# One block of S per chunk prepared in the first layer of a four-layer graph network

## The edit

Block 4 of every chunk joins the stored ones: layer 0 cuts it (VectorE), takes Ln and Exp (ScalarE), does the Newton step (VectorE), then Square and Exp (ScalarE), and ScalarE's queue stores it. Layer 3 loads five blocks per chunk and prepares three. In layer 0 the row sums are split: ScalarE copies block 0 into `rowacc`, which now lies in PSUM; VectorE adds blocks 1, 4, 6 and 7; GpSimd adds 2, 3 and 5 into `total` and does the folds. The degree products come after block 1 instead of ahead of block 0, the transpose after block 5 instead of 4, and ScalarE normalises. The step called residual (degrees to variance) stands before the Newton step on VectorE. Neighbouring work on VectorE and GpSimd has no semaphore between it other than for data.

```diff
-FRESH = (0, 2, 4, 6)
-STORED = (1, 3, 5, 7)
+FRESH = (0, 2, 6)
+STORED = (1, 3, 5, 7, 4)
+EARLY = 4
...
-    return STORED[:3] + FRESH + STORED[3:] if c == 0 else tuple(range(NBLK))
+    return (1, 3, 5, 4, 0, 2, 6, 7) if c == 0 else tuple(range(NBLK))
...
-        rowacc = work[:, 0:BW]
+        total = work[:, BW:2 * BW]
...
+        rowacc = ps[:, 4:8, :].rearrange("p a q -> p (a q)")
+        kr_e, ky_e = kr[:, KEPT - 1, :], ky[:, KEPT - 1, :]
...
+            def summed(c, b):
+                if b in (2, 3, 5):
+                    sp.wait_ge(l0_sum_g, 2 * c + (2 if b == 5 else 1))
+                elif b == 0:
+                    sp.wait_ge(l0_copied, c + 1)
+                else:
+                    sp.wait_ge(l0_sum, 4 * c + {1: 1, 4: 2, 6: 3, 7: 4}[b])
+                if b == EARLY:
+                    sp.wait_ge(e_cut, c + 1)
+            for k in range(RING, NCH * NBLK + RING):
+                sp.wait_ge(l0_mult, k - RING + 1)
+                summed((k - RING) // NBLK, (k - RING) % NBLK)
+                load(adjT, k // NBLK % NCH, k % NBLK)
...
+            for c in range(NCH):
+                block_loaded(pool, 0, c, 2)
+                block_loaded(pool, 0, c, 3)
+                if c > 0:
+                    pool.wait_ge(l0_fold, c)
+                add(total, flat(2), flat(3), ALU.add).then_inc(l0_sum_g, 1)
+                block_loaded(pool, 0, c, 5)
+                pool.wait_ge(l0_sum_g, 2 * c + 1)
+                add(total, total, flat(1), ALU.add).then_inc(l0_sum_g, 1)
+                pool.wait_ge(l0_sum, 4 * (c + 1))
+                add(total[:, 0:2 * CH], total[:, 0:2 * CH], total[:, 2 * CH:4 * CH], ALU.add).then_inc(l0_half, 1)
+                pool.wait_ge(l0_half, c + 1)
+                if c > 0:
+                    pool.wait_ge(l0_deg, c)
+                add(rows[:, :], total[:, 0:CH], total[:, CH:2 * CH], ALU.add).then_inc(l0_fold, 1)
...
-                    if tail and b == 0:
-                        l0_degree(c - 1)
                     block_loaded(pe, 0, c, b)
                     if tail and b == 0:
                         pe.wait_ge(l0_acc_taken, c)
@@ -456,7 +481,9 @@
                         setup()
                     if tail and b == 0:
                         l0_project(c - 1)
-                    if tail and b == 4:
+                    if tail and b == 1:
+                        l0_degree(c - 1)
+                    if tail and b == 5:
                         l0_transpose(c - 1, first_tail)
...
+            def l0_copy(c):
+                block_loaded(act, 0, c, 0)
+                if c > 0:
+                    act.wait_ge(l0_sum, 4 * c)
+                fn(rowacc, ring[:, 0, :, :].rearrange("p t q -> p (t q)"), ACT.Copy).then_inc(l0_copied, 1)
...
+                fn(bank[3], bank[0], ACT.Copy, scale=bc[:, R_AL:R_AL + 1]).then_inc(l0_acc_taken, 1)
+            def l0_rstd_seed(c):
+                act.wait_ge(l0_var, c + 1)
+                o.step(fn(lg[:, :], l0_ve, ACT.Ln))
+                o.settle()
+                o.step(fn(y0[:, :], lg[:, :], ACT.Exp, scale=-0.5))
+                o.settle()
+                fn(n1[:, :], y0[:, :], ACT.Square).then_inc(l0_seed, 1)
+            def l0_normalise(c):
+                act.wait_ge(l0_rstd, c + 1)
+                for t in range(TPC):
+                    last = fn(xb[:, c * CH + t * P:c * CH + (t + 1) * P], pre[:, t * P:(t + 1) * P], ACT.Identity,
+                              scale=rs[:, t:t + 1], bias=nm[:, t:t + 1])
+                last.then_inc(l0_norm, 1)
+            def early_seed(c):
+                act.wait_ge(e_cut, c + 1)
+                if c > 0:
+                    act.wait_ge(e_out, 16 * c)
+                o.step(fn(ky_e, kr_e, ACT.Ln, bias=tinyc))
+                o.settle()
+                fn(ky_e, ky_e, ACT.Exp, scale=-1.0).then_inc(e_seed, 1)
+            def early_sense(c):
+                act.wait_ge(e_inv, c + 1)
+                o.step(fn(ky_e, ky_e, ACT.Square, bias=rmu))
+                o.settle()
+                fn(ky_e, ky_e, ACT.Exp, scale=nk).then_inc(e_s, 1)
+            def early_store(c):
+                act.wait_ge(e_s, c + 1)
+                act.dma_start(s_dram[c * NS + STORED.index(EARLY)], ky_e).then_inc(e_out, 16)
...
-            l0_take(0, first=True)
-            rstd_seed(0, l0_var, l0_seed)
-            l0_keep_xt(0)
-            with act.Fori(1, NCH - 1) as c:
-                o.enter(c, 1, 1)
-                l0_take(c)
-                rstd_seed(c, l0_var, l0_seed)
-                l0_keep_xt(c)
-            o.leave(NCH - 2)
+            early_seed(0)
+            for c in range(1, NCH):
+                l0_take(c - 1, first=c == 1)
+                l0_copy(c)
+                l0_rstd_seed(c - 1)
+                l0_normalise(c - 1)
+                early_sense(c - 1)
+                early_store(c - 1)
+                l0_keep_xt(c - 1)
+                early_seed(c)
...
             l0_take(NCH - 1)
             kept_seed(0, 0, fresh=True)
-            rstd_seed(NCH - 1, l0_var, l0_seed)
+            early_sense(NCH - 1)
+            early_store(NCH - 1)
+            l0_rstd_seed(NCH - 1)
+            l0_normalise(NCH - 1)
             kept_seed(0, 1, fresh=True)
             l0_keep_xt(NCH - 1)
             kept_sense(0, 0)
             kept_seed(0, 2, fresh=True)
             kept_store(0, 0)
             kept_sense(0, 1)
+            act.wait_ge(e_out, 16 * NCH)
             kept_seed(0, 3, fresh=True)
             kept_store(0, 1)
             l1_chunk(1, first_tail=True)
...
+            def l0_scale(c):
+                dve.wait_ge(l0_seed, c + 1)
+                then(v.scalar_tensor_tensor(out=l0_n2, in0=n1[:, :], scalar=-0.5, in1=l0_ve,
+                                            op0=ALU.mult, op1=ALU.mult))
+                then(v.scalar_tensor_tensor(out=rs[:, :], in0=l0_n2, scalar=1.5, in1=y0[:, :],
+                                            op0=ALU.add, op1=ALU.mult))
+                v.scalar_tensor_tensor(out=nm[:, :], in0=l0_mv[:, :, 0], scalar=-1.0, in1=rs[:, :],
+                                       op0=ALU.mult, op1=ALU.mult).then_inc(l0_rstd, 1)
+            def l0_add(c, b, k):
+                block_loaded(dve, 0, c, b)
+                if k == 1:
+                    dve.wait_ge(l0_copied, c + 1)
+                else:
+                    dve.wait_ge(l0_sum, 4 * c + k - 1)
+                to = total if b == NBLK - 1 else rowacc
+                v.tensor_tensor(to, rowacc, ring[:, b % RING, :, :].rearrange("p t q -> p (t q)"), ALU.add)\
+                    .then_inc(l0_sum, 1)
+            def l0_add_pool(c):
+                dve.wait_ge(l0_sum_g, 2 * (c + 1))
+                dve.wait_ge(l0_sum, 4 * c + 3)
+                v.tensor_tensor(rowacc, rowacc, total, ALU.add).then_inc(l0_added, 1)
+                dve.wait_ge(l0_added, c + 1)
+            def early_cut(c):
+                a = ring[:, EARLY % RING, :, :].rearrange("p t q -> p (t q)")
+                v.scalar_tensor_tensor(out=kr_e, in0=a, scalar=CUTOFF, in1=a, op0=ALU.is_lt, op1=ALU.mult)\
+                    .then_inc(e_cut, 1)
+            def early_refine(c):
+                dve.wait_ge(e_seed, c + 1)
+                then(v.tensor_tensor(kr_e, kr_e, ky_e, ALU.mult))
+                v.scalar_tensor_tensor(out=ky_e, in0=kr_e, scalar=2.0, in1=ky_e, op0=ALU.subtract, op1=ALU.mult)\
+                    .then_inc(e_inv, 1)
+            for c in range(NCH):
+                if c > 0:
+                    l0_mix(c - 1)
+                l0_add(c, 1, 1)
+                if c == 1:
+                    for i in range(RING):
+                        dve.wait_ge(s_xa[i], 16)
+                if c > 0:
+                    l0_residual(c - 1)
+                    early_refine(c - 1)
+                if c > 0:
+                    l0_scale(c - 1)
+                l0_add(c, 4, 2)
+                if c == 0:
+                    setup()
+                    dve.wait_ge(s_xt, 16)
+                if c == 1:
+                    dve.wait_ge(s_xt_rest, 16)
+                early_cut(c)
+                l0_add(c, 6, 3)
+                l0_add_pool(c)
+                l0_add(c, 7, 4)
...
-            dve.wait_ge(l0_fold, NCH)
+            l0_mix(NCH - 1)
             kept_cut(0, 0, fresh=True)
-            l0_mix(NCH - 1)
+            early_refine(NCH - 1)
             l0_residual(NCH - 1)
-            l0_finish(NCH - 1)
+            l0_scale(NCH - 1)
             kept_cut(0, 1, fresh=True)
             kept_refine(0, 0)
```

More of the change, by code:

```diff
@@ L179, in gnn_layers_kernel @@
         bank = [ps[:, i, :] for i in range(8)]
+        rowacc = ps[:, 4:8, :].rearrange("p a q -> p (a q)")
+        kr_e, ky_e = kr[:, KEPT - 1, :], ky[:, KEPT - 1, :]
+        l0_mv = bank[2][:, 64:64 + 2 * TPC].rearrange("p (t k) -> p t k", t=TPC)
+        l0_ve, l0_n2, l0_d = (bank[2][:, 80 + i * TPC:80 + (i + 1) * TPC] for i in range(3))
         l2_mv = bank[6][:, 0:2 * TPC].rearrange("p (t k) -> p t k", t=TPC)
```

(67 more changed lines are left out.)

## The program it belongs to

```python
def layer0(x, A, alpha, W, b):              # N = 4096, F = 128
    A_ = alpha * A; A_[i, i] += 1 - alpha
    deg = A_.sum(axis=1)                    # row sums
    return relu((where(deg == 0, 0, 1 / deg)[:, None] * A_ @ x) @ W.T + b)

def layer3(z, adj, W, B, mu, sigma):
    h = z @ W + B
    mask = (adj < 0.5) & ~eye
    r = where(mask, adj, 1)
    S = where(mask, exp(-(1 / r - 1 / mu) ** 2 / (2 * sigma ** 2)), 0)
    return S @ h                            # S depends on adj alone

x = layernorm(x + layer0(x, adj, ...))      # row sums and A @ x: adjT is read
x = layernorm(x + layer1(x, adj, ...))      # message passing with a GRU cell
x = layernorm(x + layer2(x, adj, ...))      # attention with 4 heads
x = layernorm(x + layer3(x, adj, ...))
```

## Baseline

| what | value |
|---|---|
| median of 3 runs | 1621.63 us |
| profiled execution, its own time / its span | 1621.5 / 1619.5 us |
| busy in the span: PE / DVE / ACT / POOL | 94% / 91% / 62% / 48% |
| 90 to 240 us (layer 0), busy of each 30 us: PE / DVE / ACT / POOL | 29.9 / 25.6 / 1.7 / 0.0 us |
| 340 to 540 us (layer 1), busy of 200 us: PE / DVE / ACT | 184.4 / 186.1 / 194.2 us |
| 1420 to 1500 us (layer 3), busy of 80 us: PE / DVE / ACT | 72.5 / 79.0 / 79.0 us |
| one pass over a block (128 x 2048 f32): DVE / ACT | 2.29 / 1.91 to 2.00 us |
| DMA, GB/s: 90 to 240 us / 340 to 540 us / 1420 to 1500 us | 280 to 284 / 327 / 272 |

### One profiled run, no edit

The page is one execution under the profiler, slowest core; times in us unless marked ns, Lnnn a source line. Parts: engine busy times, 40 slices in busy tenths (PEclk is TensorE's granted clock), DMA queues, the critical chain, the costliest instruction groups (busy, mean ns, idle before and its releaser), DMA issues.

```text
span 1619.5 us, 23691 instructions
## 1 busy us (share of the span) xinstructions
PE 1514.2 (94%) x8438; PEld 573.6 (35%) x8438; DVE 1476.6 (91%) x2104; ACT 1011.0 (62%) x1232; POOL 780.9 (48%) x271
## 2 busy tenths in 40 slices
PE   8999999899999869999999999999999996999887
PEld 3444444344444322232323223232322323333333
DVE  5888788899999879899999999999999997999996
ACT  1000005999999955565565665555565558999995
POOL 0000000111111149999999999999999980000000
PEclk9999999999999989999999999999999998999999
DMA  9777778989888812222222222222222235577761
GB/s 388 261 280 284 284 280 282 343 307 349 329 313 341 310 51 81 90 94 81 103 83 101 88 96 90 93 79 105 79 105 79 105 150 229 218 269 269 266 265 46
DMA packets 43862, 310.27 MB, mean 192 GB/s; under 512 B 4993, under 2 KB 4994, under 8 KB 6658
## 3 DMA queue, kind: packets, MB, share of 16 engines
q1 hardware_dynamic: 39026, 273.91, 45.7%
q10 hardware_dynamic: 4752, 35.13, 5.4%
HBM read 273.37 MB, written 35.65 MB: 191 GB/s over the span
## 4 chain that ended last, share of the span: by engine, by line
PE 59%; ACT 19%; DVE 13%; issue 6%; DMA 2%; POOL 1%; DVEq 0%; ACTq 0%; SPq 0%
PE ps L421 15%; PE ps L631 12%; PE ps L588 11%; PE ps L601 11%; DVE work L1336 3%; ACT work L765 3%; ACT work L980 3%; ACT work L972 3%; ACT work L974 3%; PE ps L678 2%; PE ps L471 2%; ACT work L982 2%; DMA ring<-in_adjT_dram 2%; ACT work L769 2%; ACT work L759 1%
## 5 line engine op out<-in xcount | busy, mean ns | idle before, releaser
L387 POOL TENSOR_TENSOR work<-work,ring 128x1536 f32<-128x1536 f32 (+1 forms) x256 | 741.7, 2949 | 11.5 <-DVE work L1336 11.5
L1336 DVE SCALAR_TENSOR_TENSOR work<-ps,wn,ring 128x512 f32<-128x512 f32 x1024 | 678.5, 744 | 17.5 <-ACT ps L883 14.8
L375 POOL TENSOR_TENSOR xa<-stage,bc 128x512 f32 x8 | 38.4, 4798 | 538.2 <-DVE stage L1095 538.2
L588 PE MATMUL ps<-work,en 128*1 128x512 f32 x1024 | 265.0, 593 | 8.0 <-DVE work L1336 8.0
L631 PE MATMUL ps<-work,gat 128*32 128x512 f32 x1280 | 265.5, 593 | 5.7 <-POOL work L387 5.7
L601 PE MATMUL ps<-work,gat 128*32 128x512 f32 x512 | 262.3, 594 | 6.3 <-ACT work L930 6.3
L678 PE MATMUL ps<-work,xt 128*128 128x512 f32 x512 | 233.9, 611 | 34.4 <-ACT work L982 34.4
L590 PE MATMUL ps<-work,wd_m 128*3 128x512 f32 x512 | 262.2, 594 | 0.0
L589 PE MATMUL ps<-work,wd_h 128*2 128x512 f32 x512 | 262.2, 594 | 0.0
L613 PE MATMUL ps<-ring,wd_a 128*3 128x512 f32 x512 | 262.1, 593 | 0.0
L631 PE MATMUL ps<-work,wp 128*32 128x512 f32 x512 | 261.8, 593 | 0.0
(11 more groups left out here) (204 smaller groups left out, 2630.5 us busy)
## 6 DMA issues: line engine op xcount, KB each, us to landing
ring<-in_adjT_dram SPq DMA_DIRECT2D x160, 1024.0 KB, 5.8
ring<-in_adj_dram SPq DMA_DIRECT2D x64, 1024.0 KB, 4.8
s_kept<-work ACTq DMA_DIRECT2D x32, 1024.0 KB, 7.7
work<-s_kept SPq DMA_DIRECT2D x32, 1024.0 KB, 4.8
out_dram<-stage SPq DMA_DIRECT2D x8, 256.0 KB, 5.7
xt<-in_x_T_dram ACTq DMA_DIRECT2D x1, 1536.0 KB, 8.1
xa<-in_x_nat_dram SPq DMA_DIRECT2D x1, 1024.0 KB, 13.0
wp<-in_wpack_dram SPq DMA_DIRECT2D x1, 704.0 KB, 15.6
```

The costliest lines, as they stand in the source:

```text
L387: nc.gpsimd.tensor_tensor(tau2[:, nt % NTAU, 0:k, :], tau[:, nt % NTAU, 0:k, :], a.unsqueeze(1).broadcast_to([P, k, CH]), ALU.mult).then_i ...
L588: mm(bank[5][h * FO:h * FO + 1, :], en[:, nt, h:h + 1], tau[:, slot, h, :], **flags)
L1336: v.scalar_tensor_tensor(out=tau[:, nt % NTAU, h, :], in0=bank[h], scalar=wn[:, nt, h:h + 1], in1=a, op1=ALU.mult, op0=ALU.is_lt if h == M ...
```

## Forecast, written ahead of the run

Layer 0 was taken as bound by TensorE, layers 1 and 3 by ScalarE, layer 3 becoming TensorE-bound. Sum: 1621.6 - 35 (layer 3) + 45 (layer 0) + 4 (layer 1) = 1636, taken as 1634 us, range 1611 to 1656.

## Timing with the edit

Slower: a run takes 5.4% more time than it did.

The changed kernel takes 1710.89 us (median of 4 runs, 1708.68 to 1711.88) against 1622.06 us before: ratio 1.0545, 95% interval 1.0524 to 1.0566, 89 us slower. The profiled execution took 1711.68 us, its span 1709.9 us against 1619.5.

A forecast was written before the change was run, and what follows sets the result against it.

The forecast's parts named there:

- The mechanism: Layer 0: the seed waits for the previous chunk's store ahead of taking the accumulator, so TensorE waits; +6.5 us on seven chunks.
- The pitch of a chunk: Layer 0: one chunk's terms, from first block to taking the accumulator, sum to 36.4 us against 29.9.
- The store, 7.8 us to landing: Layer 0: the early block's store takes 7.8 us to land, as loads run beside it.
- The Newton step, two passes, 4.6 us: Layer 0: the early block's two Newton passes take 4.6 us of the chunk's 36.4 us.
- VectorE and GpSimd working at once: Named as something that could add to the forecast time; no size given.
- First block to degrees, 8.8 us: Layer 0, start of a chunk: block 0, projection, block 1 and degrees take 8.8 us.
- a lower clock: A lower granted clock after TensorE's waits could add to the forecast time; no size given.
- the wait of 6.5 us: Layer 0: TensorE waits for the accumulator's bank, adding 6.5 us on each of seven chunks.
- The forecast of +45 us for layer 0: Layer 0: 36.4 us a chunk against 29.9, +6.5 us on seven chunks, +45 us.
- The way to the other side: Layer 0: stores land in about 4.4 us, pitch near 33, some 22 us added, about 1612 us; chance of faster 0.22.
- The gain of layer 3, -35 us: Layer 3 becomes TensorE-bound at about 28.7 us a chunk: seven chunks give 3.4 us each, the first some 12.
- The start of layer 1, +4 us: Start of layer 1: the later degrees and the last early block on ScalarE add about 4 us.

## Afterwards

### Why the prediction was right in direction and wrong in size

The prediction said 1634 us (1611 to 1656), slower; 1710.89 us were measured.

**The mechanism was right, and it is the main cause of the 89 us.** The step: ScalarE's program puts the seed of the next early block ahead of taking the accumulator, and the seed must wait for the last early block's store to leave the buffer; TensorE waits. In layer 0 of the trace ScalarE idles 69.5 us for those stores and TensorE 71.1 us for ScalarE, out of the 109.6 us that the layer lost. With a second buffer, so that the seed no longer waits for the store just issued, the kernel took 1635.7 us; with ScalarE taking the accumulator first, 1637.4. The loop that this order closes is as long as the sum of its terms, and there the prediction failed.

**Three terms of the sum were too small.** The pitch of a chunk was forecast at 36.4 us and came out at 45.8.
- *The store, 7.8 us to landing*: it took 10.9. The figure was read from layer 1. Here two refilling loads of 1 MB are issued 1.15 us ahead of the store and a third 1.06 us behind it; with the loads held until 1 us behind, it landed in 4.4 us and the kernel took 1663.3. The Trainium skill (DMA: Bandwidth & Descriptors, section on issuing engines not being separate DMA queues) says that transfers started by different engines run on the same 16 DMA engines and interleave; these runs agree, 10.9 us against 4.4.
- *The Newton step, two passes, 4.6 us*: it took 8.6, as VectorE's first pass stood still beside GpSimd's addition. The prediction named VectorE and GpSimd working at once as a possible addition and gave it no time; it was 4.0 us a chunk, 28 in all. Without it, on top of the second buffer, the kernel took 1611.1 us instead of 1635.7, and so 11.6 us less than the kernel before (ratio 0.9922, 0.9895 to 0.995). With GpSimd's second addition held back until the Newton step is done and the one buffer kept, it took 1638.5 us: the order of ScalarE's program stayed, but its loop became 10.0 us a chunk shorter, as the Newton step ran alone and the later addition also moved the loads behind the store.
- *First block to degrees, 8.8 us*: 10.3 in one traced chunk and more in others. The clock was granted at 0.50 at the end of TensorE's idle stretch of 12 us, and the first block took 5.1 to 6.5 us (5.6 on average) instead of 3.67. The prediction named a lower clock too, and also left it out of the sum. The wait need not be as long as these 12 us: with GpSimd's second addition held back, TensorE waited 3.4 to 3.6 us, and the first block behind it still took 5.1 to 6.7 us, in one chunk 6.67 at a granted clock of 0.54. So the wait of 6.5 us that the prediction itself forecast is not likely to have been free of this.

Together: 3.1 + 4.0 + 1.9 = 9.0 of the 9.4 us that were missing. The forecast of +45 us for layer 0 became +109.6.

**The way to the other side was half right.** It said that stores of 4.4 us would bring a pitch near 33 us and 1612 us in all. Stores of 4.4 us were made, and the pitch was 39.6 and the time 1663.3, because the other two terms were still there.

**The gain of layer 3, -35 us, came out as -28.9.** The first chunk gave 11.0 us (12 forecast), the other seven 17.9 (24 forecast): one traced chunk takes 29.3 us and not 28.7, where TensorE still waits 1.1 us for a fresh block, and the pitch before was on average (1609.6 - 1386.5) / 7 = 31.9 us, not the 32.06 of the one chunk that was read.

**The start of layer 1, +4 us, came out as +7.1**, and another 3.1 were lost by the end of layer 1; these were not taken apart.

### What to carry to other kernels

When work is moved to an idle engine, draw the loop that its program order closes: an instruction that another engine waits for (here, taking an accumulator) must not stand behind one that waits for a store, or else the buffer needs a second copy. Price a transfer at the moment it will be issued, with what is queued just ahead of it, and not at the median of another stage. Before two engines are let loose on each other's time, look at which of their passes read two operands in SBUF: here those took turns with GpSimd, pass by pass.

### What the runs showed of the hardware

- In these traces a VectorE pass with two SBUF operands that met a GpSimd pass under way ended no earlier than that pass, and a tiny one did so too. In the kernel after, an addition of one element per partition took 2.29 us beside GpSimd's fold, which began at 353.92 us and lasted 2.38 (timeline of VectorE, 330 to 400 us):

```profile
354.02 2.29 DVE L1347 TENSOR_TENSOR wp<-ident 128x1 f32<-128x1 f32 x1
```

- It held the other way too: with two buffers, GpSimd's addition of 4.5 us took 5.92 when VectorE's pass was there first.
- About 2 us in the order of issue decided between 10.9 and 4.4 us for a store of 1 MB: two loads of 1 MB issued 1.15 us ahead of it, or held until 1.06 us behind it.
